# Decoder layer on one core: the written order of the steps on four engines replaced by another

## The chip, the cores and the metric

One Trainium2 chip, one of its cores. The metric is the device time of one launch in microseconds (us). The kernel is one program of five engines: TensorE (PE in the profile, its weight loads PEld), VectorE (DVE), ScalarE (ACT), GpSimd (POOL) and SyncE (SP), which issues most of the transfers.

## The reference

A decoder layer on x of 4 batches x 256 tokens x 256 features, in three parts, each added to x:

```python
x = x + attention(layernorm(x))        # latent attention, 16 heads, causal softmax, rotary part of 64
x = x + cross(layernorm(x), side, ctx) # per batch: two int8-quantised products with a gate between
x = x + moe(layernorm(x))              # 32 experts, 4 for each token, 40 slots an expert, and a shared expert
```

The cross part scales both operands by a smoothing vector (root of a ratio of maxima), takes row maxima, rounds to -127..127, multiplies, gates with silu, and does the same a second time. The router takes a sigmoid of the logits, the best 3 of 8 groups, the best 4 experts in them, and each token's place in its expert by a running count over all tokens before it.

## The kernel before

Tokens are 8 tiles of 128 (two for each batch). The work is cut into steps, and each engine runs its steps in the order of a table written out by hand: `TENSOR_ORDER`, `SCALAR_ORDER`, `VECTOR_ORDER`, `GPSIMD_ORDER` (from line 82). `written` turns a table into steps: the n-th time a word stands there is the n-th step of its kind. Engines meet through semaphores alone, and an engine that waits in one step runs none of the steps behind it. In `TENSOR_ORDER` a word carries the PSUM banks that it fills (`t:6`). `Ring` counts for each bank how often it was filled and emptied, and gives each step the counts to wait for. Banks 0 and 1 hold scores, bank 2 the heads' output, 3 to 7 go around.

The words that matter here: for each of 64 heads-in-a-batch `s` (scores, PE), `m` (mask and row maximum, DVE, L1154 and L1156), `e` (exponential, ACT, L927 and L929), `n` (reciprocal on DVE, L1146, then the product with it on POOL, L1513 and L1514), `t` (three transposes of the probabilities on PE, and the copy out of PSUM on ACT), and `v` (the product with the values for a pair of heads). There are four probability buffers and two score buffers, so exponential h waits for transpose h-4, and maximum h for exponential h-2. `q`, `r` and `u` make the queries of four heads for a batch (product, rotary part on DVE and POOL, transposes). `y_first` and `y_last` are the output product of a token tile, `y_add` (L1162) adds it to x.

For each batch the cross part is one chain over the engines: `x_stats`, `x_norm` (DVE), `x_T` (PE), `x_smooth` (DVE, with a root on POOL), `x_scale` (ACT), `x_back` (PE), `x_round` (DVE, L1221), `x_qT`, `x_mm` (PE), `x_gate` (DVE), `x_back2`, `x_qT2`, `x_mm2` (PE). Then comes the router: `r_stats`, `r_norm`, `r_T`, `r_logit` (PE), `r_groups`, `r_best`, `r_choose`, `r_weights` (L1357 to L1368), `r_slots` (L1378 to L1398, all DVE), `r_pos` (PE), and eight `scatter` steps on POOL (L1546) that write token rows to their experts in DRAM. `s_gate`, `s_up`, `s_down` with `s_silu` (L1406), `s_mul` (L1414), `s_add` (L1421) are the shared expert. The chains of batches 0 to 2 lie among the heads of later batches. The chain of batch 3 can only begin when the last head is done. After the last scatter the rows are loaded back, `xpT`, `gate_up`, `hidT`, `down` run the experts in 8 groups of four, their outputs are stored, and `gather` (POOL, L1560), `combine` and `mix` bring them to the tokens.

Of the kernel before, what the change touches and what calls it, by code (L numbers as in the profile page):

```python
# [87 lines left out]
s v t:7 t:5 latT:3 latT:6 x_back:47 s u:5 u:3 t:6 v q:53 x_qT:47 s t:6 s x_mm:5 t:3 u:4 u:7 s v q:65 t:4 x_back2:7 s
t:3 s v t:6 x_qT2:54 u:7 u:3 x_mm2:5 s v q:47 s r_T:3 s r_logit:5 s y_first:6 y_last u:4 y_first:7 u:3 y_last t:5
q:46 t:3 x_T:7 s t:5 v t:4 s s x_back:63 v t:5 s t:7 u:4 u:6 r_pos:3 x_qT:43 t:6 s x_mm:4 q:35 v t:4 s t:7 x_back2:6  # L90
s v s v t:3 x_qT2:54 s x_mm2:7 u:6 u:3 t:5 s q:46 t:7 s r_T:3 v r_logit:5 t:4 y_first:6 s y_first:3 r_pos:7 t:5 t:4
v t:5 s y_last t:4 y_last u:7 u:5 s v s q:63 x_T:7 t:5 s v t:4 s u:6 u:3 x_back:57 v s t:4 s s x_qT:63 t:5 t:7
x_mm:4 v s t:6 s v t:3 s x_back2:5 t:4 v t:7 t:6 x_qT2:34 y_first:5 t:7 x_mm2:6 t:3 v y_first:4 v r_T:7 y_last
r_logit:6 y_last s_gate:3 s_up:7 tail s_gate:0 s_up:1 r_pos:2 x_T:5 s_gate:6 x_back:42 s_down:5 s_up:3 x_qT:70
s_down:4 x_mm:5 s_down:2 x_back2:1 x_qT2:63 x_mm2:7 r_T:0 r_logit:4 r_pos:5 s_gate:2 s_up:1 s_down:6 xpT:3 xpT:7
gate_up:0 gate_up:4 hidT:5 gate_up:2 down:1 hidT:6 xpT:3 xpT:7 xpT:0 hidT:5 down:4 gate_up:2 gate_up:1 down:6 hidT:3
gate_up:7 hidT:0 gate_up:5 down:4 down:2 hidT:1 gate_up:6 hidT:3 down:0 down:7 hidT:5 down:4 mix:2 mix:1 mix:3
# [3 lines left out]
prepM prepM e fused t t q hT t e t latT u u e fused e e v t latT e t e q t t v t q u u t e u u e q e t e t u e u e v
t q t e e hT hT t t v t e t e fused u u e fused hT hT t v e t fused latT latT e fused x_scale e q t t e t latT latT
u u x_qscale e t v q x_qT t e e x_tanh u u t e x_scale2 q t x_qscale2 t v e x_qT2 u u e t e q r_T e r_logit u u e t
q e t t e v x_scale t e x_qscale u u e x_qT t e x_tanh e t t q v t x_scale2 t e x_qscale2 e v t x_qT2 e u u e t q e
r_T t r_logit t e t t v t e e u u t e e q t v x_scale t u u e e x_qscale e t x_qT t e t x_tanh v e t e x_scale2 t e
# [1537 lines left out]
```

## Time and profile before

| | us |
|---|---|
| median of 3 runs (390.93 to 392.37) | 391.01 |
| the profiled execution | 392.92 |
| its span, first to last instruction | 390.9 |
| PE busy in the span (81%) | 317.0 |
| DVE busy (60%) | 233.0 |
| POOL busy (52%) | 203.5 |
| ACT busy (48%) | 187.6 |

The profile gives busy times of one execution, 2.0 us of which lie outside its span. In a timeline a row is a run of equal instructions: start, duration, engine, line, operation, what is written from what, shape, count, and in brackets how long the engine sat idle before it and what released it. All products are recorded on L512 and all transposes on L521, as these are the lines of two helpers, so a step is known by its tiles. A product of 32-bit operands is recorded as two passes, so its count is twice that of the program's matmuls.

### The profile page before, as it was taken

What the parts mean: (1) busy time and instruction counts of PE and PEld (TensorE: products, weight loads), DVE (VectorE), ACT (ScalarE), POOL (GpSimd) and SP (SyncE); (2) the same over time, 40 slices, a digit from 0 to 9 for tenths busy, and PEclk for the clock granted to TensorE, in tenths of its full rate; (3) what the DMA queues carried; (4) which work ended last, traced back from release to release, by engine and by line L of the source; (5) the groups of instructions that cost most, each with busy time, mean ns of one, the idle gap of its engine ahead of it and who ended that gap; (6) DMA issues with size and microseconds to landing.
All of it is one profiled execution on the core that took longest, in us unless ns stands there. A gap on an engine that the chain in (4) does not pass through costs nothing.

```text
span 390.9 us, 6715 instructions
## 1 busy us (share of the span) xinstructions
PE 317.0 (81%) x2024; PEld 221.3 (57%) x2024; DVE 233.0 (60%) x902; ACT 187.6 (48%) x584; POOL 203.5 (52%) x274
## 2 busy tenths in 40 slices
PE   2779999999999989999897987996932527998960
PEld 1345656566886656755666664784821414656850
DVE  2348557355367777987899778379644711380343
ACT  2336769668568977179852788321320001432000
POOL 1217866668558462397897999403500160001774
PEclk9989999999999999999999999998865575999995
DMA  8999630000001000000000052230040005122453
GB/s 301 406 385 314 257 122 2 2 2 2 0 1 43 0 2 2 2 0 8 34 9 5 9 201 85 80 123 0 6 161 21 1 2 139 56 78 85 129 141 109
DMA packets 18183, 32.44 MB, mean 83 GB/s; under 512 B 4185, under 2 KB 12116, under 8 KB 17508
## 3 DMA queue, kind: packets, MB, share of 16 engines
q1 hardware_dynamic: 15652, 28.77, 21.1%
q0 software_dynamic: 2496, 3.25, 3.3%
q8 instruction: 17, 0.28, 0.3%
q14 instruction: 18, 0.15, 0.1%
HBM read 26.88 MB, written 8.84 MB: 91 GB/s over the span
## 4 chain that ended last, share of the span: by engine, by line
PE 42%; DVE 21%; issue 12%; POOL 12%; ACT 6%; DMA 5%; POOLq 1%; DVEq 0%; ACTq 0%; SPq 0%
PE psum L512 32%; PE psum L521 10%; POOL expert_rows L1546 3%; DMA region_b<-expert_out,slot_gather 2%; POOL region_t L1514 2%; POOL region_b L1560 2%; POOL region_t L1513 1%; DVE bn_stats L1065 1%; DVE q_rope_tmp L1134 1%; ACT region_t L929 1%; DVE region_x L1156 1%; DVE q_chunk L1139 1%; ACT region_r L868 1%; ACT region_t L927 1%; POOL rstd L1501 1%
## 5 line engine op out<-in xcount | busy, mean ns | idle before, releaser
L512 PE MATMUL psum<-region_h,region_b 128*128 128x256 f32 (+1 forms) x352 | 73.7, 347 | 1.6 <-issue 1.2
L1514 POOL TENSOR_SCALAR region_t<-region_t,prob_rsums 128x256 f32<-128x256 f32 x64 | 61.8, 966 | 0.0
L512 PEld LDWEIGHTS psum<-region_h,region_b 128*128 128x128 f32 x352 | 52.6, 191 | 11.6 <-issue 7.0
L1513 POOL TENSOR_SCALAR region_t<-region_t,prob_rsums 128x128 f32<-128x128 f32 x64 | 39.8, 622 | 26.5 <-DVE prob_rsums L1146 25.7
L512 PE MATMUL psum<-region_c,region_h 128*128 128x512 f32 (+1 forms) x128 | 47.6, 621 | 0.0
L1560 POOL DMA_INDIRECT region_b<-expert_out,slot_gather x20 | 20.5, 1026 | 44.4 <-DMA expert_out<-region_h 38.6
L1546 POOL DMA_INDIRECT expert_rows<-h_moe,slot_scatter x32 | 33.2, 1039 | 15.2 <-DVE slot_scatter L1391 8.0
L868 ACT ACTIVATE region_t<-psum 128x384 f32<-128x384 f32 x64 | 30.4, 491 | 14.9 <-PE psum L521 14.7
L927 ACT ACTIVATE region_t<-region_x,neg_max 128x128 f32<-128x128 f32 x64 | 25.8, 403 | 23.9 <-DVE neg_max L1156 20.7
L521 PE MATMUL psum<-consts,region_t 128*128 128x128 f32 x192 | 31.8, 281 | 3.5 <-POOL region_t L1514 3.5
L512 PE MATMUL psum<-w_folded_out,region_g 128*128 128x256 f32 (+1 forms) x136 | 32.3, 383 | 0.0
L929 ACT ACTIVATE region_t<-region_x,neg_max 128x256 f32<-128x256 f32 x64 | 32.1, 501 | 0.0
L521 PEld LDWEIGHTS psum<-consts,region_t 128*128 128x128 f32 x192 | 21.7, 141 | 14.2 <-POOL region_t L1514 7.1
L512 PE MATMUL psum<-region_t,region_h 128*64 128x256 f32 (+1 forms) x256 | 27.9, 338 | 0.7 <-ACT region_t L868 0.7
L512 PEld LDWEIGHTS psum<-region_c,region_h 128*128 128x128 f32 (+1 forms) x128 | 16.1, 187 | 20.9 <-issue 19.6
L512 PEld LDWEIGHTS psum<-w_folded_out,region_g 128*128 128x128 f32 (+1 forms) x136 | 24.6, 187 | 3.7 <-issue 0.3
L868 ACT ACTIVATE region_b<-psum 128x512 f32<-128x512 f32 x40 | 22.2, 592 | 9.4 <-PE psum L521 9.3
L1156 DVE CUSTOM_DVE_ANT_0 region_x<-psum,consts 128x256 f32<-128x256 f32 x64 | 26.7, 417 | 0.0
L1472 DVE SCALAR_TENSOR_TENSOR x_residual<-region_b,token_weights,x_residual 128x256 f32<-128x256 f32 x20 | 9.7, 484 | 24.9 <-DMA region_b<-expert_out,slot_gather 24.9
L512 PEld LDWEIGHTS psum<-region_t,region_h 128*64 128x64 f32 x256 | 15.7, 136 | 13.9 <-issue 8.8
L1146 DVE RECIPROCAL prob_rsums<-prob_sums 128x2 f32<-128x2 f32 x64 | 10.1, 158 | 21.7 <-ACT region_t L929 21.4
L1500 POOL TENSOR_SCALAR var_eps<-mean_var 128x2 f32<-128x2 f32 x12 | 2.8, 234 | 37.3 <-DVE mean_var L1067 37.3
(206 smaller groups left out, 631.2 us busy)
## 6 DMA issues: line engine op xcount, KB each, us to landing
region_b<-in_expert_w_dram SPq DMA_DIRECT2D x10, 384.0 KB, 4.1
region_a<-in_fold_w_dram SPq DMA_DIRECT2D x3, 1152.0 KB, 9.8
region_a<-in_expert_w_dram SPq DMA_DIRECT2D x9, 384.0 KB, 8.8
expert_out<-region_h SPq DMA_DIRECT2D x8, 256.0 KB, 2.2
region_c<-in_expert_w_dram SPq DMA_DIRECT2D x5, 384.0 KB, 4.8
side_inputs<-in_expert_w_dram SPq DMA_DIRECT2D x4, 384.0 KB, 4.4
expert_rows<-region_g SPq DMA_DIRECT2D x10, 132.5 KB, 11.6
region_h<-expert_rows SPq DMA_DIRECT2D x5, 256.0 KB, 4.7
```

Source lines behind the costliest of these rows:

```text
L512: return nc.tensor.matmul(out_, lhsT, rhs, start=first, stop=last)
L521: return nc.tensor.transpose(out_, in_, ident if idn is None else idn)
L868: return nc.scalar.activation(out_, in_, ACT.Copy, scale=scale)
L927: nc.scalar.activation(pr[:, 0:P], s[:, 0:P], ACT.Exp, bias=nmax[:, hn, 0:1], scale=-1.0, accum_out=sums[:, hn, 0:1])
L929: nc.scalar.activation(pr[:, P:3 * P], s[:, P:3 * P], ACT.Exp, bias=nmax[:, hn, 1:2], scale=-1.0, accum_out=sums[:, hn, 1:2]).then_inc(sg[ ...
L1146: v.reciprocal(rsum[:, hn, :], sums[:, hn, :]).then_inc(sg["rsum_ready"], 1)
L1156: v.tensor_tensor_reduce(negS[:, hn % 2, P:3 * P], s[:, P:3 * P], c_(C_MASK, 2 * P), -1.0, 1e38, ALU.add, ALU.min, nmax[:, hn, 1:2]).then_ ...
L1472: ins = v.scalar_tensor_tensor(xres[:, t, :], gbuf[:, n, :], wtok[:, t, k:k + 1], xres[:, t, :], ALU.mult, ALU.add)
L1513: g.tensor_scalar(pr[:, 0:P], pr[:, 0:P], rsum[:, hn, 0:1], None, ALU.mult)
L1514: g.tensor_scalar(pr[:, P:3 * P], pr[:, P:3 * P], rsum[:, hn, 1:2], None, ALU.mult).then_inc(sg["probs_normed"], 1)
L1546: g.indirect_dma_start(out=xp_dram, out_offset=bass.IndirectOffsetOnAxis(ap=scat[:, NJ * b + j, k:k + 1], axis=0), in_=h3[:, b % 2, j, :], ...
L1560: g.indirect_dma_start(out=gbuf[:, n, :], out_offset=None, in_=y_dram, in_offset=bass.IndirectOffsetOnAxis(ap=gath[:, t, k:k + 1], axis=0) ...
```

## The change

The four tables are written anew, and some steps fill other banks. The code that runs the steps, the instructions, their number on each engine and the loads are the same. The first lines of the table for PE, and a line of the one for POOL:

```diff
-setup hT:0 hT:1 fused:2 fused:3 prepM:45 latT:6 prepM:70 latT:1 q:24 u:3 u:5 attention prepM:67 prepM:43 s s q:56
+setup hT:0 hT:1 fused:6 fused:2 prepM:63 prepM:11 latT:7 latT:5 q:72 u:3 u:6 attention prepM:75 prepM:47 prepM:53
...
-scatter scatter scatter scatter x_gate r_stats r_choose scatter scatter scatter scatter scatter scatter scatter
...
+scatter scatter r_stats scatter r_choose scatter scatter scatter scatter scatter scatter scatter scatter gather gather
```

The first place is PE at the end of the attention. `region_t,region_h` is the product with the values, `consts,h_moe` the transposes of the third batch's router, `w_folded_out,region_g` the output product of batch 3, `small_weights,h_moeT` the logits, `h_moeT,small_weights` the gate and up products of the shared expert. Before:

```order
L512 MATMUL psum<-w_folded_out,region_g 128x256 x6
L512 MATMUL psum<-region_t,region_h 64x256 x2
L512 MATMUL psum<-region_t,region_h 64x128 x2
L521 MATMUL psum<-consts,h_moe 128x128 x4
L512 MATMUL psum<-w_folded_out,region_g 128x256 x2
L512 MATMUL psum<-small_weights,h_moeT 64x32 x8
L512 MATMUL psum<-w_folded_out,region_g 128x256 x2
L512 MATMUL psum<-h_moeT,small_weights 128x256 x16
```

Now:

```order
L512 MATMUL psum<-region_t,region_h 64x256 x2
L512 MATMUL psum<-region_t,region_h 64x128 x2
L521 MATMUL psum<-consts,h_moe 128x128 x4
L512 MATMUL psum<-small_weights,h_moeT 64x32 x8
L512 MATMUL psum<-w_folded_out,region_g 128x256 x16
L512 MATMUL psum<-h_moeT,small_weights 128x256 x8
```

All 16 products of batch 3's output now stand behind the logits, where 12 of them stood ahead of the router's transposes, and of the shared expert one up product has gone forward into the attention.

The second place is DVE in the cross part of batch 3, from the first operation on its transposed input (L1190) to the smoothing vector (L1197). L1357 to L1368 and L1378 to L1398 are router operations of batch 2, L1406 and L1414 belong to the shared expert. Before (L1378 to L1397 are eight rows more):

```order
L1074 TENSOR_SCALAR h_cross<-x_residual,mean_var,rstd 128x256 x2
L1357 TENSOR_TENSOR route<-route,scores 128x256
L1361 TENSOR_REDUCE slot_f32<-route 128x8
L1363 TENSOR_REDUCE route<-slot_f32 128x2
L1364 TENSOR_SCALAR route<-route 128x2
L1365 RECIPROCAL route<-route 128x2
L1366 TENSOR_SCALAR route<-route 128x2
L1368 TENSOR_TENSOR h_moe<-slot_f32,route 128x2x4
L1190 TENSOR_REDUCE smooth<-psum 128x2
L1192 SCALAR_TENSOR_TENSOR smooth<-smooth,rden 128x2
L1378 TENSOR_SCALAR route<-psum 128x64
```

Now:

```order
L1074 TENSOR_SCALAR h_cross<-x_residual,mean_var,rstd 128x256 x2
L1406 SCALAR_TENSOR_TENSOR region_t<-region_t,psum 128x512
L1190 TENSOR_REDUCE smooth<-psum 128x2
L1192 SCALAR_TENSOR_TENSOR smooth<-smooth,rden 128x2
L1414 SCALAR_TENSOR_TENSOR region_t<-region_t,psum 128x512
L1197 TENSOR_SCALAR smooth<-smooth 128x2
L1198 RECIPROCAL smooth<-smooth 128x2
L1202 TENSOR_SCALAR w_scaledT<-side_inputs,smooth 128x256 x2
```

The seven router operations from L1357 and the ten from L1378 have left this stretch for later places of the same chain, and two single operations of the shared expert stand in it.

The third place is PE in the cross part of batch 1, from the bf16 transposes (`x_qT`) to the product (`x_mm`, `qT_bf16`) that needs ACT's copy of them. Before:

```order
L521 MATMUL psum<-ident_bf16,q_bf16 128x128 x8
L512 MATMUL psum<-consts,smooth 128x128 x2
L521 MATMUL psum<-consts,region_t 128x128 x3
L512 MATMUL psum<-region_h,region_b 128x128
L512 MATMUL psum<-region_h,region_b 128x256
L512 MATMUL psum<-qT_bf16 128x256 x4
```

Now:

```order
L521 MATMUL psum<-ident_bf16,q_bf16 128x128 x8
L512 MATMUL psum<-consts,smooth 128x128 x2
L512 MATMUL psum<-qT_bf16 128x256 x4
L512 MATMUL psum<-region_t,region_h 64x256 x2
L512 MATMUL psum<-region_t,region_h 64x128 x2
```

The transposes and scores of a head that stood between the two have moved away, and nothing stands there now.

## Rows read from the trace of the kernel before

**Rows 1.** The page: busy time by engine, then TensorE by 40 slices.
```profile
PE 317.0 (81%) x2024; PEld 221.3 (57%) x2024; DVE 233.0 (60%) x902; ACT 187.6 (48%) x584; POOL 203.5 (52%) x274
...
PE   2779999999999989999897987996932527998960
```

**Rows 2.** Windows by stage: start:end, length, busy us of each engine, clock, DMA.
```profile
28.00:116.00 88.00, 86.26 (x558) 58.42 (x559) 49.69 (x224) 62.39 (x211) 58.88 (x83) 1.00 0.25 82
116.00:155.00 39.00, 37.01 (x232) 23.42 (x231) 28.52 (x112) 31.65 (x105) 22.11 (x31) 1.00 0.04 12
155.00:201.00 46.00, 42.54 (x277) 29.40 (x275) 39.07 (x166) 30.86 (x97) 34.05 (x46) 1.00 0.03 10
201.00:255.00 54.00, 46.37 (x319) 34.21 (x320) 39.68 (x159) 31.57 (x98) 42.08 (x55) 1.00 0.20 70
...
266.00:298.00 32.00, 17.39 (x82) 13.78 (x81) 20.41 (x59) 7.84 (x18) 10.50 (x12) 0.72 0.17 57
...
357.00:391.00 34.00, 20.84 (x96) 18.01 (x96) 10.69 (x23) 0.00 (x0) 20.52 (x20) 0.88 0.43 116
```

**Rows 3.** Timeline of PE, from the end of the attention to the last router.
```profile
246.42 2.75 PE L512 MATMUL psum<-w_folded_out,region_g 128*128 128x256 f32 x12
249.01 0.49 PE L521 MATMUL psum<-consts,region_t 128*128 128x128 f32 x3
...
254.62 0.66 PE L521 MATMUL psum<-consts,h_moe 128*128 128x128 f32 x4 [0.18 <-DVE h_moe L1074]
...
257.75 7.07 PE L512 MATMUL psum<-h_moeT,small_weights 128*128 128x256 f32 x32
...
265.55 0.66 PE L521 MATMUL psum<-consts,h_cross 128*128 128x128 f32 x4 [0.20 <-DVE h_cross L1074]
...
271.49 1.12 PE L521 MATMUL psum<-consts,x_scaledT 128*128 128x128 f32 x4 [3.55 <-ACT x_scaledT L868]
...
273.25 3.62 PE L512 MATMUL psum<-small_weights,region_t 128*128 128x256 f32 x8
...
279.81 1.89 PE L512 MATMUL psum<-small_weights,region_t 128*128 128x256 f32 x8
281.54 0.60 PE L512 MATMUL psum<-qT_bf 128*128 128x256 bf16 x4
...
286.88 0.44 PE L521 MATMUL psum<-consts,x_scaledT 128*128 128x128 f32 x2 [3.01 <-ACT x_scaledT L868]
...
297.62 1.12 PE L521 MATMUL psum<-consts,h_moe 128*128 128x128 f32 x4 [5.06 <-DVE h_moe L1074]
```

**Rows 4.** Timeline of DVE, in the same stretch.
```profile
257.16 0.19 DVE L1290 TENSOR_SCALAR scores<-scores 128x64 f32<-128x64 f32 x1 [0.43 <-ACT scores L1014]
...
264.77 0.73 DVE L1074 TENSOR_SCALAR h_cross<-x_residual,mean_var,rstd 128x256 f32<-128x256 f32 x2
...
267.21 0.68 DVE L1190 TENSOR_REDUCE smooth<-psum 128x2 f32<-128x512 f32 x1
...
270.20 0.16 DVE L1197 TENSOR_SCALAR smooth<-smooth 128x2 f32<-128x2 f32 x1
...
276.91 0.69 DVE L1421 TENSOR_TENSOR x_residual<-psum,x_residual 128x512 f32<-128x512 f32 x1 [1.72 <-PE psum L512]
...
278.11 0.69 DVE L1221 TENSOR_SCALAR q_bf<-region_r 128x1024 bf16<-128x1024 f32 x1
```

**Rows 5.** Groups of instructions by form, POOL: busy us, mean ns, idle before.
```profile
L1514 POOL TENSOR_SCALAR region_t<-region_t,prob_rsums 128x256 f32<-128x256 f32 x64 | 61.8, 966 | 0.0
...
L1513 POOL TENSOR_SCALAR region_t<-region_t,prob_rsums 128x128 f32<-128x128 f32 x64 | 39.8, 622 | 26.5 <-DVE prob_rsums L1146 25.7
```

**Rows 6.** Windows of TensorE's clock (the figure behind POOL's count).
```profile
268.00:270.00 2.00, 0.00 (x0) 0.00 (x0) 1.83 (x10) 0.00 (x0) 0.70 (x1) 1.00 0.00 0
...
272.00:277.00 5.00, 5.00 (x16) 4.28 (x15) 2.83 (x7) 2.45 (x6) 3.82 (x4) 0.50 0.04 5
```

**Rows 7.** Timeline of PE, at the end of the experts.
```profile
355.05 1.08 PE L512 MATMUL psum<-side_inputs,region_r 128*64 128x256 f32 x8 [0.60 <-ACT region_r L868]
```

More of the change, by code:

```diff
@@ L88 @@
[L88 to L97, printed above, removed]
+setup hT:0 hT:1 fused:6 fused:2 prepM:63 prepM:11 latT:7 latT:5 q:72 u:3 u:6 attention prepM:75 prepM:47 prepM:53
@@ new lines @@
+prepM:46 q:73 q:64 u:7 u:3 s s hT:4 hT:7 s s u:3 u:6 s s t:5 s s t:4 fused:6 t:3 t:5 s s prepM:57 prepM:43 v v t:6 t:3
+t:4 t:5 q:74 fused:6 s s u:5 u:4 v v latT:3 latT:7 s s t:4 t:6 s s t:3 t:7 q:56 q:73 v v u:3 u:5 u:4 u:7 t:6 t:5 s s
+t:3 t:7 s s q:65 q:37 v v t:3 t:4 s u:7 u:6 s hT:3 hT:7 s s t:4 t:6 s s y_first:5 t:4 t:6 v v y_last t:6 t:4 fused:5
+fused:4 u:6 u:7 y_first:5 hT:3 hT:4 s fused:3 latT:6 latT:7 y_last fused:4 s s v v t:4 t:3 s s x_T:6 q:75 v s t:5
+latT:4 t:6 t:7 latT:3 x_back:57 u:6 u:3 q:46 x_qT:57 v x_mm:4 q:75 u:4 u:3 s s t:4 t:7 s s x_back2:5 t:3 s s s s
@@ new lines @@
+x_qT2:65 t:4 t:7 x_mm2:6 v v t:3 q:65 r_T:4 t:7 v r_logit:4 y_first:6 y_last y_first:3 y_last u:4 u:5 u:6 u:7 q:35 v
+t:6 t:7 t:5 s s t:7 x_T:4 r_pos:6 u:7 u:3 s s x_back:57 s s s s t:3 x_qT:54 x_mm:5 v v t:7 t:5 t:4 q:63 x_back2:7 s s
+v v x_qT2:74 x_mm2:7 q:54 t:3 t:6 t:5 t:4 s s r_T:4 v v r_logit:6 y_first:4 y_first:7 y_last y_last u:5 u:3 u:7 u:6
+t:4 t:3 t:5 s s t:6 s s x_T:5 q:43 s s x_back:34 r_pos:7 v v s s x_qT:63 u:5 u:4 t:6 x_mm:7 t:4 t:7 t:5 s s s t:3 s
+t:4 v v t:3 t:7 x_back2:5 v v x_qT2:65 x_mm2:7 s_up:5 t:6 t:4 t:3 t:7 v v r_T:3 r_logit:3 y_first:6 y_first:3 y_last
@@ L98 @@
+y_last s_gate:4 tail s_gate:7 r_pos:2 x_T:1 s_up:0 s_up:6 x_back:57 s_gate:4 x_qT:53 x_mm:1 s_down:5 s_down:3
+x_back2:1 s_down:0 x_qT2:52 x_mm2:7 r_T:3 r_logit:4 r_pos:4 s_gate:5 s_up:5 s_down:6 xpT:7 xpT:4 xpT:1 xpT:0 xpT:7
+gate_up:1 gate_up:2 gate_up:5 gate_up:4 hidT:6 hidT:2 gate_up:7 gate_up:3 hidT:4 down:6 down:1 down:4 hidT:5 hidT:2
+gate_up:7 gate_up:6 down:1 down:3 hidT:2 hidT:4 hidT:7 down:3 down:1 down:5 mix:4 mix:7 mix:0
 """
 SCALAR_ORDER = """
-hT hT fused fused prepM latT prepM latT q u u prepM prepM e e q prepM e u u e t t prepM e e q t t e u u hT e t t v e
@@ L101 @@
[L101 to L105, printed above, removed]
@@ L119 @@
[L119 to L123 removed]
+setup ln1_stats ln1_norm latents prepM prepM latents r r prepM prepM prepM ln1_stats ln1_norm prepM ln1_stats r r r r
@@ new lines @@
+m m n m m n n m m n n m m ln1_stats n n n prepM m prepM m latents r r n n m m latents n wx n m m m m ln1_norm n n n n
+r r r r m m m n m n r r r r n n m m ln1_norm m m n n n m m n n n y_add latents wx latents m y_add latents x_stats m m
+n x_norm x_T m m x_smooth n n latents r r m x_back x_round r n n r n x_mm x_gate x_smooth2 m m m m n n x_back2 m m
+x_round2 r r n n x_mm2 r_stats m r_norm r m r n n wx n n r_groups r_best y_add y_add r_choose x_stats r_weights r r
+x_norm m m x_T x_smooth m m x_back n m m n n n x_round r_slots x_mm x_gate x_smooth2 m m x_back2 n n m m x_round2 n n
@@ L133 @@
+gather gather gather
 """
```

47 lines of the change are left out of this document (21 added, 26 removed).

## The prediction

> **What bounds the kernel now.** I read the page first, then windows by stage, then the timelines of PE and DVE at the end, then POOL's groups.
>
> The page shows PE busy 81% of the span, more than any other engine, and shows where it isn't: nine or more tenths nearly throughout the attention, two to eight tenths in the slices from about 270 to 330 us [rows 1]. So there are two regimes, and the windows put numbers to them [rows 2]. From 28 to 255 us PE idles 1.74, 1.99, 3.46 and 7.63 us in the four stages, 14.8 us in 227. There the end is set by how much work PE has, and by these short waits. From 266 to 298 us PE is busy 17.4 of 32 us at a mean clock of 0.72. That stretch is the cross part of batch 3, where each step waits for the one before it on another engine, and PE's idle times of 3.55, 3.01 and 5.06 us stand ahead of its steps [rows 3]. In such a chain a foreign step on DVE that stands ahead of a step of the chain costs its whole duration.
>
> **The change part by part.** The instructions and their counts stay, so PE's 317 us of work stay. What moves is their place. I follow the changed order up to the end in five terms.
>
> *1. PE's work ahead of the third router's transposes (`consts,h_moe`, 254.62 us).* By the orders, the same heads and queries stand ahead of it as before, with two differences. The 12 products of `y_first` for the two tiles of batch 3 have gone behind it. Twelve passes took 246.42 to 249.01 = 2.59 us from start to start [rows 3], so two tiles are 5.2 us. One up product of the shared expert has come in: four such steps took 7.07 us [rows 3], so one is 1.8 us. Sum: -3.4 us.
>
> *2. PE's waits up to there.* The views of before can't show these, since they arise from the new neighbours. Two bounds come from the stages [rows 2]: if all 227 us idled as the best stage (1.74 of 88, 2.0%), 4.5 us would be left of 14.8, a gain of 10 us. If they idled as the worst (7.63 of 54, 14%), it would be 32 us, a loss of 17 us. To choose, I walked the three chains of batches 0 to 2. In each, eight waits of PE can be filled with other work. Adding up PE's steps that stand between the links (each step at its start-to-start time), before had 34.5, 25.8 and 26.8 us of it, and now has 32.0, 27.3 and 27.1: the first chain has lost 2.5 us, the others have gained 1.8. What counts is where: nothing at all now stands between `x_qT` and `x_mm` of batch 1, or between `x_qT2` and `x_mm2` of batches 1 and 2. Against the usual length of each link, what is missing rises from 12.3 to 13.2 us, so +0.9. Then POOL: a head's normalising takes 0.62 + 0.97 = 1.59 us there [rows 5], and the new order asks for transposes in groups of two to four. At three places I find a fourth transpose behind a step that POOL does first: the root of batch 0 (about 1.2 us), four scatters that now stand together (0.8), the root of batch 2's gate (1.4). Some of these replace waits that before had of the same kind, so I take +2 of the 3.4. Together +3 us, much nearer to a doubling of one stage's small idle than to either bound.
>
> *3. From those transposes to the start of batch 3's chain (`consts,h_cross`), 10.9 us before (254.62 to 265.55).* Now PE has in this stretch the transposes, a wait for ACT's copy, the logits, all 32 passes of the output product (6.9 us), two gate products (3.5) and the counts: 12.8 us. DVE has groups, best and choose, which were 257.16 to 264.77 = 7.6 us with the statistics in between [rows 4], now with both `y_add` and the root behind them, so about 12.4 us. The longer counts: +1.9 us. If the copy were hidden and the two gate products slipped behind, 0; if all of the moved 5.2 us showed, less than 5.2.
>
> *4. The chain of batch 3 (265.55 to 297.62, 32.1 us).* Here steps of the second router and of the shared expert stand on DVE, and they move. Before, L1190 starts at 267.21 though its transposes end at 266.21, for L1357 to L1368 run first. Now one L1406 (0.67 us) stands there, under the transposes: -0.9. L1197 starts at 270.20, 2.1 us after L1192, for the ten slot operations. Now only L1414 stands there, under the root (0.9 us): -1.2. L1221 starts at 278.11 behind an addition (L1421) that waited 1.72 us for a PE product [rows 4]. Now the weights' operations (1.87 us) stand there, and ACT's scaling is done at 276.2 anyway: -1.7. Before `x_mm` (281.54) PE runs a down product of 1.89 us [rows 3], which is now behind: -1.1. Sum -5.0. It costs in one place: two down products now follow `x_mm`, 3.5 us, ahead of `x_back2`, for which before there were 4.7 us (282.14 to 286.88). At full clock they fit.
>
> At half clock they don't. Before, PE stopped at 267.94, the clock was still 1.00 from 268 to 270, and 0.50 from 272 to 277 [rows 6], and one down product took 3.62 us instead of 1.89 [rows 3]. In the new order PE's longest stop ahead of these products is about 2.3 us, just under what preceded that fall. If the clock falls, the two products take about 7 us, and about 2.8 us of the gain are lost: -2.2. I take -4, nearer to the full clock, as the stop is shorter than the row's.
>
> The Trainium skill ("TensorE: Matmul & The Clock Gate", section "What's actually happening") says that the throttled clock is the default and activity releases it. By that rule a chain that leaves PE idle earns no full clock, and this term would be -2.2, the sum -1.3. The trace agrees with the rule at 272 to 277 us, and not yet at 268 to 270.
>
> *5. Router of batch 3, experts, gathers.* The steps of the last router, its scatters and POOL's gathers stand as before: 0. In the experts the transposes and downs now stand in groups of three, so the last down no longer waits 0.60 us for ACT's copy [rows 7]: -0.6. All 16 one-hot steps on DVE now stand behind the last gate, so `mix` starts a few us later. It is covered by the gathers, which end 10 us after the last `mix` product. If that cover were gone, up to 3 us would show.
>
> Sum: -3.4 + 3.0 + 1.9 - 4.0 - 0.6 = -3.1 us, against the profiled 392.9 (span 390.9 and 2.0 around it): 389.8. The profiled execution is 1.9 us above the median 391.0, so for the median I take 391.0 - 3.1 = 387.9 us.
>
> **The rivals.**
> *Slower: the groups starve PE.* With scores by twos and fours and transposes by twos and fours, PE asks for four normalised heads within 4 x 0.33 us, and POOL delivers one each 1.59 us [rows 5]. If PE isn't late enough, each group waits. At 0.5 us for each of the 16 groups of four heads, that is 8 us, with the 0.9 of the links 8.9 in place of 3.0: the sum is +2.8, 393.8 us. It decides from 8.1 us on. For it: batches 1 and 2 already idle 3.5 and 7.6 us. Against: POOL is busy 59 of 88 us in the first attention stage, and all but one batch of scatters has left the attention, about 8 us of POOL's time.
> *No change.* The clock falls in batch 3's chain, the rest as forecast: -1.3 us, 389.7.
> *Faster still.* PE's waits don't grow and the clock stays up: -3.4 + 0 + 1.9 - 5.0 - 0.6 = -7.1, 383.9 us. For it: POOL's scatters of batch 1 now lie in its idle time of the last chain.
> That the order doesn't hold on the chip I leave out, as each engine runs its list in order.
>
> **How the numbers follow.** Half a percent, 2.0 us, is about what a measurement of this kernel can tell from no change. The forecast has a chance of 0.35, faster still 0.15, no change 0.25, slower 0.25. That makes 0.50 faster, 0.25 within, 0.25 slower. The bounds of term 2 dominate the range: its outer ends (-10, +17) are unlikely, so I go from 381.5 (waits 3 us fewer than before, clock up) to 396 (waits of 11 us). The faster cases alone span 381.5 to 389.
>
> **What would show it.** Right: `consts,h_moe` of batch 2 about 0.5 us earlier than 254.62; 12.8 us from there to `consts,h_cross`; 28 us from that to the next `consts,h_moe` (32.1 before), with L1197 under 1.2 us behind L1192; PE's idle time in the attention near 18 us. Wrong: idle time of 23 us and more with waits on POOL L1514, or a chain of batch 3 still over 30 us with the clock at 0.50 in the two down products.

## The result, and the profile after

The changed kernel takes 382.45 us in the median (381.02 to 382.54), the kernel before 391.51 us in the runs beside it (390.93 to 392.37). The ratio is 0.9759 (95%: 0.9738 to 0.978): 9.1 us faster, where 3.1 were forecast. The direction was right and the time lies inside the range. The size is three times the forecast, and the step that missed is term 2. That the range holds the time is luck in part: its low end was drawn for waits of 3 us less, and the waits grew.

The page of the changed kernel, and two of its groups on GpSimd, answer to [rows 1, 5]:

```profile
PE 312.1 (82%) x2024; PEld 223.3 (59%) x2024; DVE 228.0 (60%) x902; ACT 185.8 (49%) x584; POOL 202.9 (53%) x274
...
PE   2779999999999898997999988799742628995990
...
L1514 POOL TENSOR_SCALAR region_t<-region_t,prob_rsums 128x256 f32<-128x256 f32 x64 | 61.2, 956 | 0.0
L1513 POOL TENSOR_SCALAR region_t<-region_t,prob_rsums 128x128 f32<-128x128 f32 x64 | 40.9, 640 | 18.9 <-DVE prob_rsums L1146 18.7
```

The first row is the one to stop at. TensorE (PE) runs the same 2024 products and is busy 4.9 us less than before. The prediction took that number as fixed.

Windows of the changed kernel by stage, cut at the same steps as [rows 2] (start:end, length, busy us and count of PE, weight loads, DVE, ACT, POOL, then granted clock, DMA):

```profile
28.00:116.00 88.00, 85.53 (x562) 59.46 (x560) 50.05 (x233) 62.19 (x218) 59.49 (x86) 1.00 0.27 87
116.00:155.00 39.00, 35.34 (x233) 23.09 (x232) 28.13 (x112) 32.46 (x103) 24.26 (x32) 1.00 0.01 1
155.00:199.00 44.00, 40.41 (x251) 28.58 (x252) 37.37 (x156) 26.92 (x82) 27.20 (x38) 1.00 0.01 3
199.00:248.00 49.00, 43.12 (x317) 32.95 (x315) 38.01 (x168) 33.01 (x108) 38.90 (x51) 1.00 0.25 82
261.00:288.00 27.00, 17.55 (x97) 14.03 (x93) 20.97 (x61) 7.79 (x18) 18.81 (x22) 0.86 0.26 82
```

Up to the third router's transposes PE idles 15.6 us in 220, where [rows 2] had 14.8 in 227. So the gain of the attention is not idle time that went away. The window of batch 3's chain is 5 us shorter, with the clock at 0.86 in place of 0.72.

The timeline of PE in the changed kernel from the end of the attention on (start, us, engine, line, product, idle time ahead of it and what ended that), against [rows 3]:

```profile
248.19 0.66 PE L521 MATMUL psum<-consts,h_moe 128*128 128x128 f32 x4
...
250.21 7.17 PE L512 MATMUL psum<-w_folded_out,region_g 128*128 128x256 f32 x32
257.22 3.62 PE L512 MATMUL psum<-h_moeT,small_weights 128*128 128x256 f32 x16
...
261.14 0.66 PE L521 MATMUL psum<-consts,h_cross 128*128 128x128 f32 x4
...
265.09 0.60 PE L521 MATMUL psum<-consts,x_scaledT 128*128 128x128 f32 x4
...
270.00 0.72 PE L521 MATMUL psum<-ident_bf,q_bf 128*128 128x128 bf16 x8 [2.15 <-DVE q_bf L1221]
...
271.84 1.03 PE L512 MATMUL psum<-qT_bf 128*128 128x256 bf16 x4 [0.15 <-ACT qT_bf L868]
272.66 4.18 PE L512 MATMUL psum<-small_weights,region_t 128*128 128x256 f32 x16
277.51 0.44 PE L521 MATMUL psum<-consts,x_scaledT 128*128 128x128 f32 x2 [0.67 <-ACT x_scaledT L868]
...
287.63 1.12 PE L521 MATMUL psum<-consts,h_moe 128*128 128x128 f32 x4 [5.15 <-DVE h_moe L1074]
```

DVE there, against [rows 4], and then the clock, against [rows 6]:

```profile
260.35 0.74 DVE L1074 TENSOR_SCALAR h_cross<-x_residual,mean_var,rstd 128x256 f32<-128x256 f32 x2 [1.22 <-POOL rstd L1501]
...
261.83 0.69 DVE L1190 TENSOR_REDUCE smooth<-psum 128x2 f32<-128x512 f32 x1 [0.15 <-PE psum L521]
262.56 0.16 DVE L1192 SCALAR_TENSOR_TENSOR smooth<-smooth,rden 128x2 f32<-128x2 f32 x1
...
263.52 0.17 DVE L1197 TENSOR_SCALAR smooth<-smooth 128x2 f32<-128x2 f32 x1 [0.19 <-POOL smooth L1525]
...
269.25 0.69 DVE L1221 TENSOR_SCALAR q_bf<-region_r 128x1024 bf16<-128x1024 f32 x1
```

```profile
268.00:270.00 2.00, 0.00 (x0) 0.00 (x1) 1.83 (x9) 1.15 (x4) 1.70 (x2) 1.00 0.08 21
270.00:272.00 2.00, 1.85 (x13) 1.52 (x14) 1.79 (x10) 1.24 (x2) 1.39 (x3) 0.59 0.02 0
272.00:274.00 2.00, 2.00 (x8) 1.64 (x7) 1.02 (x3) 0.28 (x2) 1.70 (x3) 0.55 0.03 1
```

L1197 starts 0.96 us behind L1192, where it was 2.28 (267.92 to 270.20 us). The clock did fall after the stop of 2.15 us, but it was back before the two down products ended: together they take 4.18 us, between the 3.5 of full clock and the 7 of half.

The last down product of the experts, which waited 0.60 us [rows 7], waits no longer:

```profile
344.40 1.03 PE L512 MATMUL psum<-side_inputs,region_r 128*64 128x256 f32 x8
```

Put together, from one profiled execution to the other (starts of the named PE steps):

| stretch | before, us | after, us | difference | forecast |
|---|---|---|---|---|
| 23.8 us to `consts,h_moe` of batch 2 | 230.8 | 224.3 | -6.5 | -0.4 (terms 1 and 2) |
| to `consts,h_cross` of batch 3 | 10.9 | 12.95 | +2.0 | +1.9 (term 3) |
| to `consts,h_moe` of batch 3 | 32.1 | 26.5 | -5.6 | -4.0 (term 4) |
| to the end of the last down product | 58.5 | 57.8 | -0.7 | -0.6 (term 5) |
| to the end | 34.8 | 35.0 | +0.2 | 0 |

The sum is -10.5 us in the span. The medians differ by 9.1, as the profiled execution of before (392.92 us) was 1.4 us above this median.

For the first stretch I took every PE step from its first product to the first product of the next step, and counted as waiting what lies behind its last product's end. Waits went from 14.8 to 15.6 us (+0.8), the steps themselves from 216.0 to 208.75 (-7.2). Of that, -3.6 are the moved steps (two `y_first` out, one up product in). The other 3.6 us are the same steps taking less time: the 64 score steps 46.6 -> 44.3 us, the 32 `pv` steps 26.0 -> 24.1, and the rest +0.6. So theory A: **a step is cheaper beside one of its own kind**. `pv` works on a 128*64 tile of the array, nearly all other steps on 128*128, and the runs of neighbouring 64-wide steps (`pv` and the logits) fell from 35 to 20 (counting every 64-wide product of this stretch, those that prepare weights too, the entries into such a run fell from 40 to 22). Rivals: the forecast's groups that starve PE, the place of the second router's steps, and GpSimd's scatters.

### The profile page after: what moved, and what is told of

The parts are those of the page before. It is cut to its first block, busy times and chain, and to the rows that moved or that the text cites. A ratio compares the mean times of both kernels' runs of the same rounds, so it can differ in the third digit from the quotient of the medians.

```text
span 380.4 us, 6714 instructions
## 1 busy us (share of the span) xinstructions
PE 312.1 (82%) x2024; PEld 223.3 (59%) x2024; DVE 228.0 (60%) x902; ACT 185.8 (49%) x584; POOL 202.9 (53%) x274
## 4 chain that ended last, share of the span: by engine, by line
PE 36%; POOL 23%; DVE 16%; issue 12%; ACT 9%; DMA 4%; POOLq 1%; SPq 0%; DVEq 0%; ACTq 0%
PE psum L512 28%; PE psum L521 8%; POOL region_t L1514 6%; POOL expert_rows L1546 5%; POOL region_t L1513 4%; POOL region_b L1560 3%; ACT region_t L929 2%; ACT region_t L927 2%; DVE q_rope_tmp L1134 1%; DVE q_chunk L1139 1%; ACT region_r L868 1%; DMA region_h<-expert_rows 1%; DVE region_b L1139 1%; DVE h_moe L1074 1%; POOL rstd L1501 1%
## 5 line engine op out<-in xcount | busy, mean ns | idle before, releaser
L512 PE MATMUL psum<-region_h,region_b 128*128 128x256 f32 (+1 forms) x352 | 71.0, 349 | 6.6 <-DVE region_b L1456 4.0
L512 PEld LDWEIGHTS psum<-region_h,region_b 128*128 128x128 f32 x352 | 55.0, 194 | 14.8 <-DVE neg_max L1156 4.6
L1513 POOL TENSOR_SCALAR region_t<-region_t,prob_rsums 128x128 f32<-128x128 f32 x64 | 40.9, 640 | 18.9 <-DVE prob_rsums L1146 18.7
L521 PE MATMUL psum<-consts,region_t 128*128 128x128 f32 x192 | 28.9, 278 | 4.5 <-POOL region_t L1514 2.8
L512 PE MATMUL psum<-w_folded_out,region_g 128*128 128x256 f32 (+1 forms) x136 | 31.1, 382 | 0.0
L868 ACT ACTIVATE region_t<-psum 128x384 f32<-128x384 f32 x64 | 27.4, 493 | 7.6 <-PE psum L521 7.5
L512 PE MATMUL psum<-region_t,region_h 128*64 128x256 f32 (+1 forms) x256 | 25.2, 333 | 1.2 <-ACT region_t L868 1.1
L1154 DVE CUSTOM_DVE_ANT_0 region_x<-psum,consts 128x128 f32<-128x128 f32 x64 | 18.2, 285 | 10.9 <-ACT region_t L929 5.8
L868 ACT ACTIVATE region_g<-psum 128x512 f32<-128x512 f32 x19 | 11.3, 595 | 19.5 <-PE psum L521 17.5
L521 PE MATMUL psum<-consts,region_h 128*128 128x128 f32 x60 | 12.3, 329 | 8.4 <-DMA region_h<-expert_rows 7.8
```

Of the source, the lines that this page charges most:

```text
L512: return nc.tensor.matmul(out_, lhsT, rhs, start=first, stop=last)
L521: return nc.tensor.transpose(out_, in_, ident if idn is None else idn)
L868: return nc.scalar.activation(out_, in_, ACT.Copy, scale=scale)
L1154: v.tensor_tensor_reduce(negS[:, hn % 2, 0:P], s[:, 0:P], c_(C_MASK, P), -1.0, 1e38, ALU.add, ALU.min, nmax[:, hn, 0:1])
L1513: g.tensor_scalar(pr[:, 0:P], pr[:, 0:P], rsum[:, hn, 0:1], None, ALU.mult)
```

## The experiments

The diffs show words of the tables with the number of the step added. A stretch is from the start of one named step to that of another, in the profiled execution. Ratios are to the kernel before on the same chip.

**e1: split the pairs.** Ten pairs like this one, of 14:

```diff
-v14 v15 t34
+v14 t34 v15
```

> The changed kernel with ten of its 14 pairs of pv steps split: the second pv of each goes behind the step that followed the pair. Theory (a change of the matrix tile costs PE time): each split adds one entry to and one exit from 128*64 products, 0.09 + 0.10 us, and 0.05 us in the first product, 0.24 us, so PE's busy time up to the third router's transposes rises by 2.4 us and the time by 1.5 to 3 us. Rival (pairs only rearrange, PE's time per step came from elsewhere): within 0.7 us.

From the first scores to the third router's transposes the stretch grew from 211.4 to 213.6 us, +2.25. PE's steps took 2.13 us more, of which `pv` 1.66, and the waits 0.12. In the timelines of PE the pair of the changed kernel stands first, then e1:

```profile
146.97 1.52 PE L512 MATMUL psum<-region_t,region_h 128*64 128x256 f32 x16
148.43 0.55 PE L521 MATMUL psum<-consts,region_t 128*128 128x128 f32 x3
```

```profile
147.28 0.55 PE L521 MATMUL psum<-consts,region_t 128*128 128x128 f32 x3 [0.28 <-POOL region_t L1514]
147.76 0.87 PE L512 MATMUL psum<-region_t,region_h 128*64 128x256 f32 x8
148.56 1.98 PE L512 MATMUL psum<-region_c,region_h 128*128 128x512 f32 x4
```

Sixteen products of a pair take 1.46 us from start to start, eight of a single step 0.80; and the transposes ahead of the single one take 0.48 us up to its first product (147.28 to 147.76), where the same transposes behind the pair take 0.38 up to a 128*128 step (148.43 to 148.81 in the changed kernel). Theory A holds in that stretch. The medians show it weakly: 383.17 us, ratio 0.9801 (0.9769 to 0.9833), against 0.9759 (0.9738 to 0.978) for the change, intervals that overlap. The profiled execution was the fastest of the six (381.06 us), as its start was 1.8 us quicker and its experts 1.5 us.

**e15: make the neighbour as wide as the rest.**

```diff
-last = mm_halves(bank(item)[:, j * E:(j + 1) * E], h3T[:, b, k, j * P:(j + 1) * P],
+last = mm(bank(item)[:, j * E:(j + 1) * E], h3T[:, b, k, j * P:(j + 1) * P],
```

> The changed kernel with the router's logits as full products of 128*128 instead of two halves of 128*64 each; the same result with half as many instructions. In the changed kernel a pv step (128*64) with logits behind it takes 0.68 us from start to start, one with a 128*128 step behind it 0.75 to 0.80. Theory (it is the change of the matrix tile's width that costs): pv of the pairs ahead of the logits of batches 0 and 1 now takes 0.78 us or more, and the logits start as late. Rival (the cost belongs to the kind of the step or to its bank): still 0.68 us.

PE's timeline at the logits of batch 0, first the changed kernel, then e15:

```profile
153.59 0.87 PE L512 MATMUL psum<-region_t,region_h 128*64 128x256 f32 x8
154.29 0.61 PE L512 MATMUL psum<-small_weights,h_moeT 128*64 128x32 f32 x16
```

```profile
153.47 0.87 PE L512 MATMUL psum<-region_t,region_h 128*64 128x256 f32 x8
154.27 1.08 PE L512 MATMUL psum<-small_weights,h_moeT 128*128 128x32 f32 x8
```

The same `pv` takes 0.70 us ahead of 64-wide logits and 0.80 ahead of 128-wide ones (0.65 and 0.75 at batch 1). Kind, bank and place are the same. It is the change of the tile's width that costs, 0.10 us on the way out, and e1's rows show as much on the way in. The whole run took 382.78 us, a single execution. The Trainium skill ("TensorEngine Tiling (Array Packing)", section "Key Properties") says that a change of the tiling mode drains TensorE. The trace agrees in that each change has a price, about 0.10 us; that a drain is what takes it is not shown.

**e2: the pairs alone.** In the kernel before, 24 `pv` steps go together in twos (nothing on the other engines), such as

```diff
-t3 v0 s6 s7 t4 u4 u5 t5 hT2 v1
+t3 s6 s7 v0 v1 t4 u4 u5 t5 hT2
```

> The kernel before with 24 of its pv steps put together in twos and nothing else moved; runs of 128*64 products fall from 35 to 24. Theory (tile change): PE's busy time up to the third router's transposes falls by 11 x 0.24 = 2.6 us, and the time by 1.5 to 3 us, less where a pair waits for its copies. Rival (grouping starves PE, as the prediction's slower case had it): PE's waits on POOL and ACT grow by 3 us or more and the time does not fall, 0 to +3 us.

394 us, ratio 1.0068 (1.0046 to 1.009): slower. PE's steps took 1.6 us less up to the third router, as theory A says (2.6 were expected), and its waits grew by 5.2 us: on copies of ScalarE (ACT) ahead of `pv` and the scores +1.8, on POOL's norms +1.4, the rest on steps of the chains and others that came later. So the rival of the prediction exists: grouping on PE starves PE when the other engines keep their old order. In the change all four lists are grouped alike, and the waits grew by 0.8.

**e9: the scatters back.** The changed kernel with batch 1's scatters in the attention (and gone from behind `x_T3`, where the change has them):

```diff
-n55 n56 n57 n58 x_gate2 n59 r_choose1 n60
+n55 r_choose1 scatter8 scatter9 n56 scatter10 scatter11 n57 scatter12 scatter13 n58 scatter14 scatter15 x_gate2 n59 n60
```

> The changed kernel with the eight scatters of batch 1 back in the attention: GpSimd runs the router's root behind the norm of head 55 and then two scatters behind each of the norms 55 to 58, as the kernel before had them between its norms. Theory (PE's waits stayed small in the grouped order because POOL no longer carries these scatters): eight scatters at 1.28 us are 10.2 us of POOL ahead of the last norms, of which POOL's idle time there takes 3 to 5, so the third router's transposes come 4 to 7 us later and the end 3 to 6 us. Rival (POOL had room for them, and their place does not matter): under 1 us.

392.5 us, ratio 1.0019 (1.0003 to 1.0036): it takes back the whole gain. The group of the heads' transposes on PE, in the last stage of the attention (count, busy us, mean ns, idle before and its releasers), first in the changed kernel, then in e9:

```profile
L521 PE MATMUL psum<-consts,region_t 128*128 128x128 f32 x48 | 7.4, 278 | 2.2 <-POOL region_t L1514 0.9 <-DVE region_r L1228 0.5 <-ACT region_t L868 0.4
```

```profile
L521 PE MATMUL psum<-consts,region_t 128*128 128x128 f32 x48 | 8.3, 299 | 10.9 <-POOL region_t L1514 10.1 <-DVE region_r L1228 0.5 <-ACT region_b L868 0.3
```

The stage is 11.2 us longer: 9.2 us of waits for POOL, and 4.4 us of PE's steps at a lower clock behind them, less other waits. POOL has no room for these scatters at this place, the only one that was run, so their leaving it is a condition of the grouped order. I expected 4 to 7 us; the clock was not in my sum.

**e7, e10, e13: the second router's counts.** PE idled 2.00 us at 208 us for DVE's mask, ahead of `r_pos1`. In the kernel before (e7), and then on top of e5 with the scatters behind the attention (e10, e13):

```diff
-y_first5 r_pos1:7 t48 t49 v23 t50 s53 y_last4 t51 y_last5 u28:7
+y_first5 t48 t49 v23 t50 s53 y_last4 t51 y_last5 r_pos1:7 u28:6
```

(e7 also: DVE's `r_slots1` behind `y_add5`, POOL's first scatters behind norms 52 and 53. e10, e13: DVE's `r_slots1` behind `x_norm2`, all eight scatters behind POOL's `x_T3`, and banks `x_T2:6 u30:7` in e10, `x_T2:3 u30:7 u31:6` in e13.)

> The kernel before with the counting products of batch 1's router (r_pos) behind the output products of batch 1 instead of ahead of them, where PE idled 2.00 us for DVE's chosen mask; DVE's slots of that router follow behind y_add, and four scatters on GpSimd go behind the norms they stood ahead of. Theory (the 2.00 us was a wait on PE's path): the third cross transposes (x_T of batch 2) and everything behind come 1.5 to 2.5 us earlier. Rival (DVE's chain of choose, weights, slots and additions sets that end anyway): within 0.7 us.

> The kernel of e5 (the kernel before with batch 3's chain in the new order on VectorE, TensorE and GpSimd) with the second router's part of the change added: the eight scatters of batch 1 go behind the attention on GpSimd, the counting products behind the output products on TensorE, and the slots of batch 1 behind the normalisation on VectorE; no grouping of heads. Theory (e7 failed only because norms and ropes queued behind scatters whose slots came late): the 2.00 us wait for the mask goes and waits on POOL shrink, so the third router's transposes come 2 to 4 us earlier than in e5 and the end 2 to 4 us. Rival (without the grouped order the next wait takes the place of each one removed): within 1 us of e5.

> As e10, with the bank of the third cross transposes exchanged with that of the next group of query transposes, so that the cross transposes no longer wait for ScalarE's copy out of their bank, which took 2.34 us in e10. Theory (that bank was all that hid the gain): third router's transposes 2 to 4 us earlier than in e5, the end 2 to 4 us earlier. Rival (without grouping the next wait takes the place of each one removed): within 1 us of e5.

The 2.00 us went each time, and each time the stretch from the second to the third router's transposes grew: by 5.2, 3.6 and 3.1 us over the kernel before. Ratios: 1.0085 (1.0051 to 1.012), and 0.9952 and 0.996, where e5 has 0.988. In e7 ropes queued behind scatters whose slots came late (2.86 us). In e10 the cross transposes waited 2.34 us for a bank. In e13 (timeline of PE, then windows):

```profile
211.82 0.90 PE L521 MATMUL psum<-consts,region_t 128*128 128x128 f32 x3 [2.24 <-POOL region_t L1514]
...
225.57 1.09 PE L521 MATMUL psum<-consts,h_cross 128*128 128x128 f32 x4 [2.83 <-ACT region_b L868]
```

```profile
212.00:216.00 4.00, 4.00 (x17) 3.49 (x18) 0.73 (x6) 1.36 (x5) 1.25 (x2) 0.64 0.00 0
```

The next step in the list, a head's transposes, waits 2.24 us for POOL in its stead, and the cross transposes wait for a copy. The clock is at 0.64 behind that stop, which can't be put down to the move. Here is the same window in the kernel before, and then in e4, which runs the same order up to there with the same stop of 2.00 us:

```profile
212.00:216.00 4.00, 3.87 (x26) 3.52 (x27) 3.61 (x19) 2.10 (x7) 2.88 (x5) 1.00 0.00 2
```

```profile
212.00:216.00 4.00, 4.00 (x20) 3.52 (x20) 3.15 (x15) 2.08 (x6) 2.88 (x4) 0.76 0.01 0
```

e5, from which e13 is made, has 0.70 there. The rival holds: the mask's wait stood in front of others, and moving one step buys nothing. Why the change doesn't have these waits was not isolated further than e9.

**e14, e11: the two `y_first` (terms 1 and 3).** Undone in the changed kernel (e14, with DVE's additions and choice in the old order), and made alone in the kernel before (e11, with the addition moved):

```diff
-v30 v31 r_T2 r_logit2 y_first6 y_first7 y_last6 y_last7
+v30 v31 y_first6 y_first7 r_T2 r_logit2 y_last6 y_last7
```

> The changed kernel with both y_first of batch 3 back ahead of the third router's transposes, and VectorE's two additions and the choice there in the order of the kernel before. Theory (terms 1 and 3 of the prediction, undone): router's transposes 5.2 us later, the stretch to the cross transposes 11 instead of 12.95 us, the end 3 us later (2.5 to 4). Rival (as e11 showed from the other side: the pieces cancel): within 1 us.

> The kernel before with the two y_first of batch 3 moved behind the third router's logits on TensorE, and on VectorE the addition they feed moved next to the other one, behind the best groups. This is term 1 of the prediction without the up product, and term 3. Theory: the third router's transposes come 4 to 5.2 us earlier, the stretch from there to the cross transposes grows by 1.5 to 3 us, and the end is 2 to 3 us earlier. Rival (the two steps filled waits of PE, which now show): transposes 1 to 2 us earlier and the end within 1 us.

e14: 387.8 us, ratio 0.9904 (0.9872 to 0.9936), 5 us more than the change and above the 2.5 to 4 expected. The transposes came 5.3 us later, as term 1 has it, and the next stretch took 11.8 instead of 12.95 us. What I had not seen stands in PE's timeline and clock there:

```profile
257.65 3.62 PE L512 MATMUL psum<-h_moeT,small_weights 128*128 128x256 f32 x16
265.05 0.19 PE L512 MATMUL psum<-chosen,tri_bf 128*128 128x32 bf16 x1 [3.79 <-DVE chosen L1350]
...
266.30 5.18 PE L512 MATMUL psum<-h_moeT,small_weights 128*128 128x256 f32 x16
```

```profile
267.00:269.00 2.00, 2.00 (x6) 1.55 (x6) 1.74 (x7) 0.36 (x1) 1.31 (x2) 0.50 0.00 0
```

Without the `y` products behind the logits PE stops 3.79 us for the mask, the clock halves, and two up products take 5.18 us for 3.62, in front of the chain. e11 from the other side: ratio 1.009 (1.006 to 1.0119), slower. There the transposes came only 2.1 us earlier, for PE then waited 2.09 us for `h_moe`, and with the gates and both up products still ahead of `h_cross` the next stretch grew by 5.2. The chain behind it was 3.0 us shorter in this execution, which was the fastest of the six (391.92 us). The moved work alone gains nothing; that the up products' place is what it lacks follows from the two stretches and was not run by itself.

**e4, e5: the chain alone.** In the kernel before, DVE's steps of batch 3 in the new order (its first part is shown), and PE's down products behind the cross products (banks renumbered):

```diff
-x_norm3 r_weights2 x_T3 r_slots2 x_smooth3 s_silu0 s_mul0 x_back3 s_silu1 s_add0 s_mul1 x_round3
+x_norm3 s_silu0 x_T3 s_mul0 x_smooth3 s_silu1 s_mul1 x_back3 r_weights2 x_round3 r_slots2
-s_down0 s_up2 x_qT3 s_down1 x_mm3 s_down2 x_back23
+s_up2 x_qT3 x_mm3 s_down0 s_down1 x_back23 s_down2
```

and in e5 on GpSimd as well:

```diff
-x_T3 scatter16 scatter17 scatter18 scatter19 scatter20 scatter21 scatter22 scatter23 x_gate3 r_stats3
+x_T3 x_gate3 scatter16 scatter17 scatter18 scatter19 scatter20 scatter21 scatter22 r_stats3 scatter23
```

> The kernel before with only batch 3's chain in the new order: DVE's steps from the last cross normalisation to the last cross product, and PE's three down products of the shared expert behind the cross products. Theory: the whole gain of this stretch comes from here, -5 to -6 us (32.1 us from the cross transposes to the router's transposes becomes 26 to 27). Rival (part of that gain comes from the earlier stages, for instance scatters that moved or the clock): -2 to -4 us.

> The kernel before with batch 3's chain in the new order as in e4, and on GpSimd one step moved as well: the gate's root of batch 3 ahead of the eight scatters of batch 2 instead of behind them (and the router's root ahead of the last of these). In e4 the scatters started late, since their slots came late, and the chain's root queued behind them for 7 us. Theory (that queue was all that was wrong): x_back2 of batch 3 comes 5 to 6 us earlier than in the kernel before, and the time falls by 4.5 to 6 us against before. Rival (POOL's DMA issues delay the chain anyway, or the clock falls in the down products and takes the gain back): -1 to -3 us.

e4 is slower: 394.7 us, ratio 1.009 (1.0059 to 1.0121). `x_mm` of batch 3 comes 4.2 us earlier, and the next cross step, `x_back2`, 2.6 us later. POOL's timeline in e4, then e5:

```profile
277.61 1.11 POOL L1546 DMA_INDIRECT expert_rows<-h_moe,slot_scatter  x1 [9.66 <-DVE slot_scatter L1391]
...
286.86 0.98 POOL L1546 DMA_INDIRECT expert_rows<-h_moe,slot_scatter  x1 [0.30 <-issue]
287.84 0.61 POOL L1530 TENSOR_TENSOR smooth<-smooth,pos_half 128x1 f32<-128x1 f32 x1
```

```profile
280.73 0.55 POOL L1530 TENSOR_TENSOR smooth<-smooth,pos_half 128x1 f32<-128x1 f32 x1 [13.06 <-DVE smooth L1238]
281.45 1.11 POOL L1546 DMA_INDIRECT expert_rows<-h_moe,slot_scatter  x1 [0.17 <-issue]
```

The slots came later, so the eight scatters did, and the chain's root L1530 stood behind them in POOL's list for 7 us. With it in front (e5), 387 us, ratio 0.988 (0.9855 to 0.9905), 5.0 us below the kernel before, and the chain is 4.9 us shorter than there: all of it from this stretch, with the clock at 0.60 from 276 to 280 us. That the router's root also moved in e5 is not told apart here; the next run moves the gate's root alone. The Trainium skill ("PSUM — Partial Sum Buffer", section "Engine vs sequencer instructions") calls GpSimd's queue strictly first in, first out; e4 and the next run agree.

**e6: that one GpSimd step, in the changed kernel.**

```diff
-x_gate3 scatter16 scatter17 scatter18 scatter19 scatter20 scatter21 scatter22 r_stats3
+scatter16 scatter17 scatter18 scatter19 scatter20 scatter21 scatter22 x_gate3 r_stats3
```

> The changed kernel with one GpSimd step moved: the gate's root of batch 3 (L1530, 0.58 us) behind seven scatters of batch 2, as it stood before. Theory (a root queued behind scatters waits for all of them): the root comes 7 x 1.28 = 9.0 us after the first of these scatters, about 283 instead of 276 us, so the chain and the end are 6 to 7.5 us later. Rival (PE's down products and DVE cover most of it): under 2 us.

390.3 us, ratio 0.9972 (0.9943 to 1.0001). The root starts at 283.73 us instead of 275.95 and the chain is 9.0 us longer. One instruction of 0.58 us, put back, costs most of the gain.

**e3: two DVE steps of the router.**

```diff
-x_norm3 s_silu0 x_T3 s_mul0 x_smooth3 s_silu1 s_mul1 x_back3 r_weights2 x_round3 r_slots2
+x_norm3 s_silu0 r_weights2 x_T3 s_mul0 r_slots2 x_smooth3 s_silu1 s_mul1 x_back3 x_round3
```

> The changed kernel with two DVE steps of batch 2's router back in their old places: the weights ahead of the scaling that opens batch 3's chain, the slots ahead of its smoothing. Theory (a foreign DVE step ahead of a chain's step costs its duration): +2.1 us by the prediction's numbers (0.9 + 1.2), 1.5 to 3 us with the steps' own durations of 1.9 and 2.3 us. Rival (the chain waits on PE's products and POOL there anyway): under 0.7 us.

386.1 us, ratio 0.9867 (0.9834 to 0.99), 3.6 us more than the change. The chain is 2.8 us longer, 3.3 of it between `h_cross` and the first transposes back, where these steps stand. The theory holds, and the cost is above the 2.1 of the prediction's numbers.

**e8, e12: two tries for a better order.** Both start from the changed kernel. e8 takes `y_first6` ahead of the third router in place of the up product; e12 moves the transposes of heads 32 and 40 into two waits of PE.

```diff
-x_mm22 s_up0 t60
+x_mm22 y_first6 t60
-r_T2 r_logit2 y_first6 y_first7 y_last6 y_last7 s_gate0 tail s_gate1 r_pos2 x_T3 s_up1 s_up2 x_back3 s_gate2
+r_T2 r_logit2 y_first7 y_last6 y_last7 s_gate0 s_up0 tail r_pos2 x_T3 s_gate1 s_up1 x_back3 s_up2 s_gate2
```

> The changed kernel with one y_first of batch 3 taken ahead of the third router's transposes in place of an up product, the additions and statistics of batch 3 on DVE ahead of the choice, and a gate and an up product behind the cross transposes. Theory (between the router's transposes and batch 3's chain, 12.95 us, DVE waits for PE's last y product and then for POOL's root, and the choice fits into that root's time): router's transposes +0.8 us, chain's start 0.5 to 1.0 us earlier, the end -0.5 to -1 us. Rival (the up and gate products now under the chain delay it on PE): 0 to +2 us.

```diff
-s36 s37 s38 s39 x_qT20 t32 t33
+s36 s37 t32 s38 s39 x_qT20 t33
-s47 t40 x_qT1 x_mm1
+s47 x_qT1 t40 x_mm1
```

> The changed kernel with two transposes of heads moved on TensorE alone: head 32 from behind a chain step to between two score steps that waited 0.78 us for VectorE's maxima, and head 40 into the 0.71 us that x_mm of batch 1 waited for its copy. Theory (such waits on PE's path can be filled): 0.5 to 0.8 us earlier at the third router's transposes, 0.3 to 0.8 us at the end. Rival (the copy of the moved head delays a step behind it by as much): 0.

Neither is faster: 382.36 us, ratio 0.9744 (0.9725 to 0.9763), and 383.35 us, ratio 0.9784 (0.9752 to 0.9816). In e12 the transposes of head 32 waited 1.84 us for ACT in place of the scores' 0.78, and the clock was at 0.50 from 244 to 246 us. In e8's profiled execution (385.34 us, the slowest of its six) `y_first6` took 5.3 us in place of 2.6, at half clock; the windows of the clock, first of the changed kernel, then of e8:

```profile
244.00:246.00 2.00, 2.00 (x15) 1.82 (x14) 1.86 (x6) 0.40 (x2) 0.28 (x1) 1.00 0.00 0
```

```profile
244.00:246.00 2.00, 2.00 (x5) 1.63 (x6) 1.90 (x5) 0.00 (x0) 0.41 (x1) 0.50 0.00 0
```

## Why the prediction missed, by its own steps

- **Term 1 (-3.4): right.** The moved steps are 3.6 us of PE's time, and e14 gives 5.3 us for the two `y_first`. That they help depends on the rest of the order: made alone, the move gains nothing (e11).
- **Term 2 (+3.0): the step that failed.** With the waits alone it would have been +0.8. But ahead of all terms stands "the instructions and their counts stay, so PE's 317 us of work stay", and that premise is wrong: the page has 312.1. I used each step's start-to-start time as its own property, and it depends on the neighbour. The 3.6 us are 0.24 for each of the 15 runs of `pv` and logits fewer, or 0.20 for each of the 18 of all 64-wide products, and e1 put back ten for 2.1, 0.21 each. So the pair of effects is -2.8 us where I had +3.0. The rows that would have told me were in the trace of before, in which a `pv` takes 0.80 us everywhere, as it never has a neighbour of its width, and a score step 0.77 ahead of one and 0.67 ahead of a transpose, 0.75 behind one and 0.66 between steps of its own width; I added steps up without asking what stood beside them.
- **Its reasons.** The +0.9 from the links and the +2 from POOL came from PE's order alone, and neither showed. The waits ahead of the three chains' `x_` steps went from 5.3 to 5.0 us, and the heads' transposes wait less for POOL (first before, then the changed kernel):

```profile
L521 PE MATMUL psum<-consts,region_t 128*128 128x128 f32 x192 | 31.8, 281 | 3.5 <-POOL region_t L1514 3.5
```

```profile
L521 PE MATMUL psum<-consts,region_t 128*128 128x128 f32 x192 | 28.9, 278 | 4.5 <-POOL region_t L1514 2.8
```

  What grew most is a wait that the term did not name, scores that wait for DVE's maxima (all waits ahead of scores 0.9 to 2.7 us), and what paid for it is the stop of 2.00 us for the second router's mask, which is gone. e2 shows such waits where only PE is regrouped (+5.2 us). e9 shows what the prediction had only as an argument against them: with the scatters back, the waits for POOL are 9.2 us more.
- **Term 3 (+1.9): right,** +2.0. Its products also cover PE's wait for the mask, which I had not counted; without them the clock fell behind that wait in e14's profiled execution.
- **Term 4 (-4): the DVE steps right, the clock wrong.** -5.6: to the transposes back -2.0 (forecast -2.1), to `x_qT` -2.5 (-1.7), to `x_mm` -0.8 (-1.1), to `x_back2` +0.3, and -0.6 from there on, which I had not forecast. Part of this is the clock of the two executions. In e2 the old order of this chain ran behind the same stop of 3.55 us at full clock, and with the changed order e15 did so behind the same stop of 2.15 us (first e2, then e15, where [rows 6] has 0.50 and the changed kernel 0.55):

```profile
275.00:277.00 2.00, 2.00 (x13) 1.76 (x14) 1.97 (x4) 0.60 (x1) 1.39 (x3) 1.00 0.03 1
```

```profile
272.00:274.00 2.00, 1.49 (x9) 1.36 (x10) 1.65 (x8) 0.73 (x2) 1.39 (x3) 1.00 0.02 1
```

  The chain then takes 29.6 us in the old order and 26.0 in the new, -3.6, where the two executions with the fall have 32.1 and 26.5. The -1.7 is the piece that hangs on it: in e2 L1421 does not wait for a PE product, and the stretch to `x_qT` is 5.05 us, against 4.91 in the changed kernel. So the length of the stop, by which I chose the full clock, does not decide. And the fall cost less than the 2.8 us that I had: the two down products took 4.18 us (3.62 in e15), but PE waited 0.67 us more for ACT behind them, and the chain was 0.5 us longer than in e15. How often the clock falls in either order is open; e5's median, 5.0 us below the kernel before, is what the reorder is worth over six executions. The rule that the prediction weighed, from the Trainium skill ("TensorE: Matmul & The Clock Gate", section "What's actually happening"), would have made this term -2.2; the fall came, with 0.59 and 0.55 from 270 to 274 us, and the loss that I had tied to it did not. And a condition went unsaid: without POOL's root ahead of the scatters the same DVE order loses 2.3 us of chain (e4).
- **Term 5 (-0.6): right,** and `mix` starts 3.95 us late on the one-hots without moving the end, as forecast.
- **Slips without weight.** The parts of term 4 add up to -4.9, not -5.0; the range's low end, by its own terms, is 380.9, not 381.5; and the slice from 274 to 283 us is nine tenths busy, partly at half clock.
- **The rivals.** The measured time is nearest to "faster still" (383.9 us, chance 0.15), for one reason it did not name: PE's steps themselves got cheaper.

## What to carry to other kernels

Before a product's time is added up at its old value, look at what stands beside it: a change of the array's tile width costs time on both sides, and an order that groups alike steps removes it, if the other engines' lists are grouped with it. A chain that crosses engines is as fast as the worst queue it crosses, so a reorder of one engine has to be followed to every in-order queue whose inputs it delays, GpSimd's DMA issues above all. And a wait taken from one engine's list alone handed its time to the next wait in all three tries here (e7, e10, e13). Last, one profiled execution does not tell what a stretch costs where the clock may fall: look at a second one of the same order before a gain there is counted.
